# Order of the work in the head of a fused mixture, convolution and quantised feed-forward kernel

**Trace summary.** How to read it: one execution, slowest core, us unless ns; L and a number is a source line. 1 busy time by engine, 2 the same in 40 slices (tenths; PEclk the granted TensorE clock), 3 DMA queues, 4 the chain that set the end, 5 groups by cost and what they waited for, 6 DMA issues and landing times.

```text
span 1062.3 us, 13438 instructions
## 1 busy us (share of the span) xinstructions
PE 879.6 (83%) x5083; PEld 475.1 (45%) x5083; DVE 755.0 (71%) x924; ACT 474.8 (45%) x483; POOL 65.1 (6%) x75
## 2 busy tenths in 40 slices
PE   7869886769999999999899998941001899999998
PEld 7658775624444444444344443420000344444443
DVE  4575778776997788779979887879979444444443
ACT  2114232344222322246567666588566444344432
POOL 1614431000000000000000000000000000000000
PEclk9969997889999999999899999975555899999999
DMA  9398798203542243245799898568994233433342
GB/s 367 152 297 278 224 290 257 51 1 109 191 185 109 99 167 119 99 179 207 294 345 358 329 389 338 208 248 338 406 427 196 59 96 97 109 99 97 103 109 67
DMA packets 59142, 214.94 MB, mean 202 GB/s; under 512 B 5664, under 2 KB 22304, under 8 KB 42464
## 3 DMA queue, kind: packets, MB, share of 16 engines
q1 hardware_dynamic: 59104, 214.46, 57.3%
HBM read 119.94 MB, written 94.50 MB: 202 GB/s over the span
## 4 chain that ended last, share of the span: by engine, by line
PE 60%; DVE 16%; issue 15%; DMA 5%; ACT 3%; POOL 0%; SPq 0%; DVEq 0%; ACTq 0%; POOLq 0%
PE bank L1629 26%; PE bank L1694 15%; PE bank L1698 7%; DMA gated_raw<-sb_arena 3%; PE bank L1642 3%; DVE sb_arena L1096 3%; PE bank L1473 2%; PE bank L1552 2%; DVE sb_st_lo L1043 2%; DVE sb_arena L1094 1%; PE bank L1646 1%; PE bank L1508 1%; DVE sb_st_hi L942 1%; DVE sb_st_lo L943 1%; PE bank L1555 1%
## 5 line engine op out<-in xcount | busy, mean ns | idle before, releaser
L1629 PE MATMUL bank<-sb_arena 128*128 128x512 f16 x1920 | 420.8, 381 | 5.1 <-ACT sb_arena L1307 4.2
L1629 PEld LDWEIGHTS bank<-sb_arena 128*128 (+1 forms) x1920 | 188.2, 98 | 232.7 <-ACT sb_arena L1307 5.4
L1694 PE MATMUL bank<-sb_wd_region,sb_arena 128*128 128x512 f16 x704 | 159.8, 384 | 10.2 <-ACT sb_arena L1406 10.2
L1289 ACT ACTIVATE sb_arena<-bank,sb_gS 128x512 f32<-128x512 f32 x88 | 60.5, 688 | 152.7 <-PE bank L1629 133.2
L1694 PEld LDWEIGHTS bank<-sb_wd_region,sb_arena 128*128 128x128 f16 x704 | 69.5, 99 | 95.4 <-ACT sb_arena L1406 10.5
L1042 DVE TENSOR_REDUCE sb_st_hi<-sb_arena 128x1 f32<-128x2048 f32 x43 | 98.0, 2280 | 4.9 <-ACT sb_arena L1289 3.1
L1043 DVE TENSOR_REDUCE sb_st_lo<-sb_arena 128x1 f32<-128x2048 f32 x43 | 97.9, 2276 | 0.0
L1159 DVE TENSOR_TENSOR sb_arena<-bank,sb_rowv 128x512 f32<-128x512 f32 x32 | 22.1, 692 | 106.5 <-PE bank L1698 106.5
L1679 PE MATMUL bank<-sb_id,sb_wd_region 128*128 128x128 f16 x88 | 10.2, 290 | 88.5 <-ACT sb_wd_region L1202 88.5
L1698 PE MATMUL bank<-sb_wd_region,sb_arena 128*128 128x512 f16 x352 | 81.2, 379 | 0.0
L1307 ACT ACTIVATE sb_arena<-bank,sb_uS 128x512 f32<-128x512 f32 x88 | 58.7, 684 | 45.9 <-PE bank L1629 45.2
(11 more groups left out here) (193 smaller groups left out, 1028.1 us busy)
## 6 DMA issues: line engine op xcount, KB each, us to landing
gate_raw<-sb_arena SPq DMA_DIRECT2D x11, 2048.0 KB, 7.5
sb_arena<-gate_raw SPq DMA_DIRECT2D x22, 1024.0 KB, 10.1
gated_raw<-sb_arena SPq DMA_DIRECT2D x20, 1024.0 KB, 7.6
sb_arena<-gated_raw SPq DMA_DIRECT2D x20, 1024.0 KB, 14.5
up_raw<-sb_arena SPq DMA_DIRECT2D x9, 2048.0 KB, 9.5
sb_arena<-up_raw SPq DMA_DIRECT2D x18, 1024.0 KB, 13.4
x_halves<-sb_arena SPq DMA_DIRECT2D x16, 520.0 KB, 3.8
sb_arena<-x_halves SPq DMA_DIRECT2D x32, 260.0 KB, 5.2
```

The lines of the kernel that those rows point to most:

```text
L1289: A.activation(gbuf[:, slot, c * NC:(c + 1) * NC], bank[(2 * c + m if m < 2 else c) % 4][:, :], ACT.Copy, scale=gS[:, m:m + 1]).then_inc(g ...
L1629: last = T.matmul(dst, lhs, rhs_of(xh * KT + k), start=(n == 0), stop=(n == 3 * KT - 1))
L1694: T.matmul(dst, hd[:, s, i * DC:(i + 1) * DC], wdT[:, DOWN_TILES[i], wh], start=(i == 0 and wh == 0), stop=False)
```

**Old kernel.**

| what | us |
|---|---|
| time, median of 3 runs | 1064.86 (1064.6 to 1065.03) |
| the profiled execution's own time | 1064.17 |
| its span in the trace | 1062.3 |
| TensorE busy | 879.6 (83% of the span) |
| VectorE busy | 755.0 (71%) |
| ScalarE busy | 474.8 (45%) |
| idle time of TensorE before line 1498 at 71.27 us | 9.52 |

**Reference program.**

```python
# x: (128, 32, 512); layer 0: a per-sample 32x32 channel mix (weights from a small network on cond),
# then a rank-16 mixture of 4 experts with the two best gates; layer 1: a grouped convolution of 9 taps
# with a context row, then a feed-forward with quantised weights and activations
agg_w = einsum('bk,koi->boi', att, weight);  y = einsum('boi,bih->boh', agg_w, x) + agg_b
gates = softmax(top2(y @ Wr.T));  mid = einsum('tf,erf->ter', y, A)
x = x + sum_e gates_e * einsum('ter,eor->teo', mid, B) * SCALE          # "delta"
out = conv(x, weight, groups=4, pad=4) + einsum('nd,od->no', c, c_weight) + bias   # "ctx" row
up, gate = act_qdq(xq @ wu.T), act_qdq(xq @ wg.T)                       # xq = act_qdq(out)
o = act_qdq(act_qdq(gate * sigmoid_q(gate)) * up)
x = x + o @ wd.T
```

**Patch.** Three things are reordered. VectorE computes the context rows straight after the first gating, ahead of the first delta's sums, and does the second gating ahead of the low halves of step 1 and of the first weight preparation. On TensorE the z0 products of step 4 move from ahead of the step loop to behind the first convolution tile and use bank 5; in step 0 the turning of step 2 moves from ahead of the convolution to behind its second tile and the delta to behind its third. On ScalarE the copies follow that order, and the high halves of step 2 move to behind the fourth tile.

```diff
-        Z0_AFTER = {0: (1, 5), 1: (3, 6), 2: (3, 7)}
+        Z0_AFTER = {0: {0: 4, 2: 5}, 1: {3: 6}, 2: {3: 7}}
+        GATED_AFTER, DELTA_AFTER, HIGH_AFTER = {0: 1}, {0: 2}, {0: 3}
...
             z_out(0)
             gates(0)
-            for s in range(2):
-                add_delta(s)
-                x1_low(s)
             dve.wait_ge(s_pe, PE_AT["ctx"])
             ch.then(V.tensor_tensor(ctxf[0:STEPS]...
...
             V.tensor_tensor(ctxrow[CHAN:CHAN + STEPS], ctxf[0:STEPS], ctxrow[0:STEPS], ALU.subtract).then_inc(s_ev, 1)
-            prep_gate(0)
+            add_delta(0)
+            x1_low(0)
+            add_delta(1)
             z_out(1)
             gates(1)
+            x1_low(1)
+            prep_gate(0)
             prep_gate(1)
...
     # ScalarE; z0_out uses bank[s % 2 if s < 4 else 5]
             z0_out(3)
             x1_high(1)
-            z0_out(4)
             gates_exp(1)
             for s in range(STEPS):
-                if s + 2 < STEPS:
+                if 0 < s < STEPS - 2:
                     gmid_out(s + 2)
                 for t in range(SUP):
                     conv_out(s, t)
-                    if t == 1 and s + 2 < STEPS:
+                    if t == GATED_AFTER.get(s):
+                        gmid_out(s + 2)
+                    if t == HIGH_AFTER.get(s, 1) and s + 2 < STEPS:
                         x1_high(s + 2)
...
     # TensorE; z0 uses bank[s % 2 if s < 4 else 5], z0(5) waits for s_z0e 5
-                    pe.wait_ge(s_z0e, 5)
+                    pe.wait_ge(s_z0e, 4)
...
             mixed(1)
-            for t in range(SUP):
-                z0(4, t)
             for s in range(STEPS):
-                if s + 2 < STEPS:
+                if 0 < s < STEPS - 2:
                     turn_gated(s + 2)
                 for t in range(SUP):
                     convolve(s, t)
-                    if t == 0 and s + 2 < STEPS:
+                    if t == GATED_AFTER.get(s):
+                        turn_gated(s + 2)
+                    if t == DELTA_AFTER.get(s, 0) and s + 2 < STEPS:
                         delta(s + 2)
...
-                    if Z0_AFTER.get(s, (None,))[0] == t:
+                    if t in Z0_AFTER.get(s, {}):
                         for i in range(SUP):
-                            z0(Z0_AFTER[s][1], i)
+                            z0(Z0_AFTER[s][t], i)
```

More of the change, by code:

```diff
@@ L1210, in z0_out @@
                 A.activation(z0s[:, s * SUP:(s + 1) * SUP].rearrange("p t n -> p (t n)"),
-                             bank[s % 2 if s < 5 else 5][:, 0:SUP * AWN], ACT.Copy).then_inc(s_z0e, 1)
+                             bank[s % 2 if s < 4 else 5][:, 0:SUP * AWN], ACT.Copy).then_inc(s_z0e, 1)
             def gates_exp(g):
@@ L1265, in _ @@
                         gates_exp(MIX_IN[s])
-                    if Z0_AFTER.get(s, (None,))[0] == t:
-                        z0_out(Z0_AFTER[s][1])
+                    if t in Z0_AFTER.get(s, {}):
+                        z0_out(Z0_AFTER[s][t])
                     m = TURNS.get(s, {}).get(t)
@@ L1464, in z0 @@
                     pe.wait_ge(s_xt[s], 16)
-                    if s >= 5:
+                    if s >= 4:
                         if s == 6:
                             pe.wait_ge(wt_copied[1], 2)
-                        if s == 7:
-                            pe.wait_ge(s_z0e, 7)
+                        if s in (5, 7):
+                            pe.wait_ge(s_z0e, s)
                     elif s >= 2:
@@ L1472, in z0 @@
                 for k in range(KT):
-                    last = T.matmul(bank[s % 2 if s < 5 else 5][:, t * AWN:(t + 1) * AWN], xt[s][:, k, t * P:(t + 1) * P], awT[:, k],
+                    last = T.matmul(bank[s % 2 if s < 4 else 5][:, t * AWN:(t + 1) * AWN], xt[s][:, k, t * P:(t + 1) * P], awT[:, k],
                                     start=(k == 0), stop=(k == KT - 1))
```

**After the run.** The edit hardly moved the run time (-0.32%).

| | before | changed |
|---|---|---|
| time, median of 20 runs each, us | 1064.47 (1061.47 to 1067.55) | 1059.84 (1055.93 to 1066.71) |
| ratio to the kernel before, 95% interval | | 0.9968 (0.9955 to 0.9981) |
| the profiled execution's span, us | 1062.3 | 1057.9 |
| first turning of gated rows (line 1498, now 1500), us | 39.03 | 39.99 |
| VectorE's sums of step 3 begin, us | 92.07 | 90.75 |

The kernel is faster by 0.32%, with an interval of 0.19 to 0.45%, that is 2.0 to 4.8 us. Both profiles need 840.7 to 840.9 us from the first gate product to the end, so in this pair the whole difference lies in the head.

A forecast was written before the change was run, and what follows sets the result against it. The gather of step 0 was to bound the first convolution: 63.4 + 20.8 + 3.7 put VectorE's sums of step 3 at 87.9 us, 4.2 us sooner, a gain passed to the end. Forecast 1060.9 us, within 1057.0 to 1064.8 us.

The forecast's parts named there:

- the gather would set the new start: First convolution, TensorE: starts when the gather of step 0 lands, 55.7 + 1.7 + 6.0 = 63.4 us (60 to 67).
- the landing, 6.0 us: Gather of step 0's high halves: such transfers land after 6.0 us in the median.
- must be paid inside the step: TensorE, products of step 4: now inside the step, at 3.74 us for a block at full rate.
- the sum that gave VectorE's sums of step 3: VectorE's sums of step 3: 63.4 + 20.8 + 3.7 = 87.9 us, 4.2 us sooner than 92.07 us.
- this lead would pass down the steps: After the sums of step 3: VectorE's chain ends the 3.76 us wait at 109.20 us, passing the gain to the end.
- The path to a slower end: Step 2's late high halves: third step's convolution near 112.4 instead of 109.7 us, giving 1067.6 us; slower given 0.12.
- 9.4 us for the store: Store of step 2's high halves, ahead of its gather: 9.4 us on the way to the third step's convolution.

**Why the prediction was right, and where it missed.**

The main cause is that TensorE no longer stands idle for the second gating. Before, it was idle 9.52 us until VectorE's multiply let it turn the gated rows at 71.3 us, and the first convolution came behind that turning. Now the convolution proper begins at 65.0 us, when the gather of step 0, the transfer that brings the stored halves of x into the convolution's layout, has landed. Either half of the change is enough to take most or all of the wait out. With the new order on TensorE and ScalarE alone nothing waits for the gating, and the ratio to the kernel before is 0.9966 (0.9948 to 0.9983). With the new order on VectorE alone 2.31 us of the wait are left, the convolution begins at 64.75 us, and the ratio is 0.9935 (0.9909 to 0.9960). With both it is 0.9968 (0.9955 to 0.9981). The two halves remove the same wait, so their gains do not add.

The profiles do not start alike, so some times below are counted from the first turning of gated rows, which the change does not reach (39.03 us before, 39.99 us changed).

- The forecast that the gather would set the new start was right. It put the start at 63.4 us, 7.7 us after the first of the four issues at 55.7 us; it was 65.0 us. The issues began 1.0 us later in this profile, as did all the work ahead of them, and from the first issue to the convolution it took 8.3 us. The forecast took the landing, 6.0 us, from a median over stores and gathers; the four transfers of this gather landed after 6.2 to 6.7 us already in the kernel before, by 63.8 us.
- The forecast that the mixture products of step 4, which move from ahead of the first convolution to behind its first tile, must be paid inside the step was right, at 3.7 us forecast and 4.41 us measured. With these products back in the idle time ahead of the convolution, and all else as changed, VectorE's sums of step 3, the addition of the mixture's result to x, come 4.74 us sooner, counted from the first turning, and the ratio is 0.9918 (0.9893 to 0.9943), wholly below the changed kernel's interval. This move is the part of the change that costs: it leaves the wait for the gather unfilled and lengthens the step behind it.
- The step that failed is the sum that gave VectorE's sums of step 3: forecast at 87.9 us, 4.2 us sooner than before, measured at 90.75 us, 1.3 us sooner, or 2.3 us counted from the first turning. Beside the start (1.6 us late) and the products (0.7 us more), the forecast left out ScalarE's order: the casts of step 2's sums to their high fp16 halves now stand ahead of the copy of the turned rows, and TensorE waits 0.87 us for that copy. With these casts put back to their old place this wait is gone. The remaining -0.3 us were not taken apart.
- That this lead would pass down the steps held, but the end was reached by two gains that the forecast did not have. Counted from the first turning, the lead is 2.3 us at VectorE's sums of step 3, 3.0 us at the turning ahead of the third step and 5.2 us at the first gate product, of which the later start of this profile took 1.0 us back. The first gain of 0.7 us is VectorE's: from these sums to the turning it needs 16.43 instead of 17.13 us, as its small gating operations fall differently against GpSimd's. The second, of 2.2 us, lies between that turning and the first gate product, 112.25 us before and 110.05 us changed. Its two parts stand on the path to the gate products. From a turning of gate weights (at 164.75 us before, 162.93 us changed) to ScalarE's next cast it took 5.81 us before and 4.70 us changed, with TensorE's granted clock at 0.50 and 0.70 in these stretches. And the gate weight rows that VectorE then waits for took 8.30 us from issue to landing before and 7.01 us changed. The other pieces of the path differ by 0.2 us in all, the other way.

The two landings on the path that ended last, before and changed:

```profile
184.31 8.30 DMA sb_wd_region<-in_L_ffn_w_gate
...
181.38 7.01 DMA sb_wd_region<-in_L_ffn_w_gate
```

- Of the four other kernels three need 110.2 to 110.8 us for that stretch, with landings of 6.80 to 7.14 us, and the changed kernel with only the high halves of step 2 put back needs 112.40 us, with the 5.81 and 8.30 us of the kernel before. Nothing in the reorder that was tried separates the two groups: with the new order on VectorE alone, where the high halves also stand in their old place, it is 110.26 us. Why the clock rose sooner and the rows landed sooner stays open. So the forecast of 1060.9 us, 4.0 us less than before, agrees with the measured 2.0 to 4.8 us partly by luck: the gain that it had worked out was 2.3 instead of 4.2 us, and others that it did not foresee made up for it.
- The path to a slower end, in which the late high halves of step 2 hold up the third step's convolution until 112.4 us, did not come. They did start the gather of step 2 at 95.3 instead of 89.5 us, but its last part had landed by 107.1 us, and that convolution, at 107.7 us, waited for no DMA. The forecast had taken 9.4 us for the store ahead of this gather; the gather's issues began 2.8 us after the store's. With the products of step 4 back, where that step begins at 101 us, a wait of 0.29 us for this gather shows: there the slack was used up.

The stages behind the head are the same code in all six kernels and took from 838.2 to 843.8 us in their profiles. The end of a single profile can therefore not judge a change of 3 us in the head; a moment at the end of the head and repeated runs can.

**What to carry to other kernels.**

When an engine waits for a result, count what it could do in that wait and what it would wait for next. Here the gather had landed by 63.8 us in the kernel before, 7.5 us ahead of the turning, and that bounded the gain. Work that already filled the time before that gather, the products of step 4, should have stayed there: with them put back the ratio fell from 0.9968 to 0.9918. If two reorders remove the same wait, try each alone. Here VectorE's order alone, at 0.9935 (0.9909 to 0.9960), gained at least about as much as both together, at 0.9968 (0.9955 to 0.9981). When a forecast comes out, check its terms too: this one was met with other terms than its own.

**What the runs showed of the hardware.**

VectorE's small operations on two SBUF operands became much longer while GpSimd worked. In the third gating of the changed kernel a 128x128 comparison took 2.16 us; the same comparison took 0.28 us in the second gating of the kernel before, at 67.7 us, when GpSimd had nothing to do (line 903 there, 904 in the changed kernel). The timelines of VectorE, first in the kernel before and then in the changed one, and of GpSimd in the changed one:

```profile
67.71 0.28 DVE L903 TENSOR_TENSOR sb_arena<-sb_arena 128x128 f32<-128x128 f32 x1
...
99.54 2.16 DVE L904 TENSOR_TENSOR sb_arena<-sb_arena 128x128 f32<-128x128 f32 x1
101.63 0.71 DVE L905 TENSOR_TENSOR sb_arena<-sb_arena 128x128 f32<-128x128 f32 x1
...
97.44 4.12 POOL L1441 TENSOR_TENSOR sb_arena<-sb_arena 128x1024 f16<-128x1024 f32 x2 [4.95 <-ACT sb_arena L1231]
101.51 1.32 POOL L1419 TENSOR_TENSOR sb_arena<-sb_arena 128x256 f32<-128x256 f32 x2
```

The long operation begins just behind the start of GpSimd's second subtraction, at 99.5 us, and ends with it, near 101.6 us. The next ones run beside GpSimd's mixing; most took 0.6 to 0.7 us, one 0.28 us. The Trainium skill, page "SBUF — State Buffer", section "SBUF: two separate sides", says that a VectorE operation with two SBUF inputs and a GpSimd operation that reads SBUF take turns on one port pair, each for the whole instruction. The trace agrees: 2.16 us is about one of GpSimd's two subtractions, 4.12 us together, and the reduction behind the mixed operations, with one input, kept its 0.29 us.

TensorE's granted clock stood at 0.50, the level of 1.2 GHz, from 55 to 65 us in the kernel before, and at 0.58 in the mean there in the changed one. Ahead of it TensorE had waited 1.12 us for VectorE's sums in both kernels, and in the changed one it waited 6.67 us for the gather as well. The products of step 4 took 6.54 to 7.04 us where they ran from 55 us on, in three kernels, and such a block took 3.74 to 3.79 us in the full-rate stretches. The first convolution tile ran at half rate for all or nearly all of its length in every one of the kernels. Filling the wait with these products was still the better order, since at half rate they fitted into it.
